# Threshold search: passing candidates counted by a sum over a known pattern, shifted into the next candidates

**Profiler page.** The page is one execution under the profiler, slowest core; times in us unless marked ns, Lnnn a source line. Parts: engine busy times, 40 slices in busy tenths (PEclk is TensorE's granted clock), DMA queues, the critical chain, the costliest instruction groups (busy, mean ns, idle before and its releaser), DMA issues.

```text
span 573.5 us, 8570 instructions
## 1 busy us (share of the span) xinstructions
PE 466.1 (81%) x2660; PEld 358.3 (62%) x2660; DVE 427.5 (75%) x1117; ACT 257.3 (45%) x404; POOL 191.1 (33%) x156
## 2 busy tenths in 40 slices
PE   1799999779999999994000079999999999999992
PEld 1688776554555545452000067798998989989892
DVE  5999998982144988989988878987667676676611
ACT  2799996664345568763452022423132132331300
POOL 3434446002354743752100026006144162351222
PEclk9999999999899999998555556999999999999998
DMA  8970000003036867966939903002021020110111
GB/s 284 305 256 0 0 0 1 1 1 91 19 70 118 137 186 156 216 159 145 251 117 369 420 32 94 0 1 75 10 66 47 29 74 20 56 56 19 38 38 37
DMA packets 33578, 57.27 MB, mean 100 GB/s; under 512 B 3206, under 2 KB 23948, under 8 KB 33420
## 3 DMA queue, kind: packets, MB, share of 16 engines
q1 hardware_dynamic: 20588, 37.93, 18.7%
q0 software_dynamic: 12960, 18.95, 16.7%
HBM read 33.13 MB, written 23.74 MB: 99 GB/s over the span
## 4 chain that ended last, share of the span: by engine, by line
PE 49%; DVE 28%; issue 9%; DMA 4%; ACT 3%; POOL 2%; DVEq 2%; SPq 1%; POOLq 0%; ACTq 0%
PE ps L1475 16%; PE ps L1467 14%; PE ps L1291 11%; DMA rows<-in_x 4%; DVE stats L793 3%; DVE vabs L862 3%; DVE ps L956 2%; DVE arena L979 2%; PE ps L1287 2%; PE ps L1447 1%; DVE arena L1072 1%; DVE arena L1075 1%; POOL out_tokens L526 1%; PE ps L1379 1%; POOL arena L498 1%
## 5 line engine op out<-in xcount | busy, mean ns | idle before, releaser
L521 POOL DMA_INDIRECT got<-token_table,idx_get x36 | 37.5, 1040 | 171.3 <-DVE res L1222 98.0
L716 ACT ACTIVATE act_out<-ps,b_s 128x512 f32<-128x512 f32 x72 | 49.6, 690 | 90.4 <-PE ps L1467 87.5
L1291 PE MATMUL ps<-wq_s,arena 128*128 128x256 f32 x288 | 85.2, 417 | 0.8 <-ACT arena L656 0.7
L1475 PE MATMUL ps<-w_hi,hid_hi 128*128 128x256 f32 x288 | 81.4, 283 | 0.0
L1475 PE MATMUL ps<-w_lo,hid_hi 128*128 128x256 f32 x288 | 80.8, 281 | 0.0
L1475 PE MATMUL ps<-w_hi,hid_lo 128*128 128x256 f32 x288 | 80.8, 280 | 0.0
L1291 PE MATMUL ps<-wv_s,arena 128*128 128x256 f32 x288 | 68.9, 388 | 0.0
L498 POOL TENSOR_TENSOR arena<-arena 128x512 f32<-128x512 f32 x36 | 47.4, 1407 | 61.9 <-ACT arena L648 61.9
L1467 PE MATMUL ps<-ln_hi,w_hi 128*128 128x512 f32 x144 | 57.9, 402 | 1.6 <-ACT act_out L716 0.8
L1291 PEld LDWEIGHTS ps<-wq_s,arena 128*128 128x128 f32 x288 | 49.6, 193 | 15.3 <-ACT arena L656 2.6
L1291 PEld LDWEIGHTS ps<-wv_s,arena 128*128 128x128 f32 x288 | 53.4, 193 | 7.8
(11 more groups left out here) (177 smaller groups left out, 895.3 us busy)
## 6 DMA issues: line engine op xcount, KB each, us to landing
token_table<-rows SPq DMA_DIRECT2D x18, 520.0 KB, 3.7
rows<-in_x SPq DMA_DIRECT2D x18, 512.0 KB, 5.2
rows<-in_x POOLq DMA_DIRECT2D x18, 512.0 KB, 7.4
out_tokens<-vabs SPq DMA_DIRECT2D x18, 512.0 KB, 13.6
arena<-in_inv_basis SPq DMA_DIRECT2D x18, 256.0 KB, 2.8
w_raw<-in_w SPq DMA_DIRECT2D x2, 1024.0 KB, 6.8
arena<-in_fwd_basis SPq DMA_DIRECT2D x1, 1242.0 KB, 6.7
got<-token_table,idx_get POOLq DMA_INDIRECT x36, 2.9
```

Of the source, the lines that this page charges most:

```text
L521: pool.indirect_dma_start(got[b][:, j, :], None, table[:, :], bass.IndirectOffsetOnAxis(idx_get[:, b, j:j + 1].bitcast(u32), 0)).then_inc( ...
L716: act.activation(act_out[:, t % 4, :], ps[:, 2 + t % 2, :], ACT.Gelu_apprx_tanh, bias=b1_s[:, t:t + 1]).then_inc(s5_gelu, 1)
L1291: ins = pe.matmul(o, lhs[:, h * CHUNK + j * P:h * CHUNK + (j + 1) * P], w[:, h, :], start=bias is None and h == 0, stop=h == HALVES - 1)
L1475: ins = pe.matmul(o, x[b][:, t, js], w[:, t, :], start=t == 0 and x is hid_hi and w is w2_hi, stop=last)
```

**Old kernel.**

| what | before |
|---|---|
| median of 3 runs | 575.7 us (573.03 to 577.39) |
| the profiled execution, its own time | 575.2 us |
| its span in the profile | 573.5 us |
| PE busy | 466.1 us (81%) |
| DVE busy | 427.5 us (75%) |
| granted TensorE clock, mean | 0.915 of full |
| chain that ended last | PE 49%, DVE 28%, issue 9%, DMA 4% |

**Task.**

```python
weights = (jnp.einsum('bsd,do->bso', x, wr) + br)[..., 0]
k = max(1, int(CAPACITY * s))
kk = k - 1 if k > 1 else 1
_, idx = jax.lax.top_k(weights, k)
sel_idx = idx[:, :kk]
sel = jnp.take_along_axis(x, sel_idx[:, :, None], axis=1)
h = jax.nn.gelu(jnp.einsum('bkd,dh->bkh', sel, w1) + b1)
y = jnp.einsum('bkh,hd->bkd', h, w2) + b2
y = y * jnp.take_along_axis(weights, sel_idx, axis=1)[..., None]
processed = jnp.zeros_like(x).at[batch_idx, sel_idx].set(y)
return processed + x
```

**Modification.** In the first ten rounds the three instructions that masked the candidates with the passes, took the largest, and merged it with the next digits are replaced. Each candidate's pass (0 or 1) now has 2^21 added and is summed over the seven columns by the same instruction's accumulator. The sum is 7 * 2^21 plus the count of passes, a float whose lowest bits are the count. A second instruction shifts its bit pattern into place and combines it by exclusive or with a tile `above`, which is made from the round's first candidate and a table that cancels the bits of 7 * 2^21. The last round is as before.

```diff
+COUNT_STEP = 2.0 ** 21
+COUNT_BITS = int(np.float32((CAND - 1) * COUNT_STEP).view(np.int32))
...
-                link(dve.tensor_scalar(passed[:, 1:n], total(n)[:, 1:n], target, -1.0, ALU.is_ge, ALU.mult))
-                link(dve.tensor_tensor(masked[:, 0:n], passed[:, 0:n], cand[r % 2][:, 0:n], ALU.bitwise_and))
-                link(dve.tensor_reduce(prefix.bitcast(f32), masked.bitcast(f32)[:, 0:n], AX.X, ALU.max))
                 if r + 1 < len(SHIFTS):
-                    link(dve.tensor_tensor(cand[(r + 1) % 2], prefix.broadcast_to([P, CAND]), ci[:, r + 1, :], ALU.bitwise_or))
+                    dve.tensor_tensor(above, cand[r % 2][:, 0:1].broadcast_to([P, CAND]), ci[:, r + 1, :], ALU.bitwise_xor)
+                    link(dve.scalar_tensor_tensor(over[:, 1:n], total(n)[:, 1:n], target, const("step").broadcast_to([P, n - 1]),
+                                                  ALU.is_ge, ALU.add, accum_out=digit))
+                    link(dve.scalar_tensor_tensor(cand[(r + 1) % 2], digit.bitcast(i32).broadcast_to([P, CAND]), SHIFTS[r], above,
+                                                  ALU.logical_shift_left, ALU.bitwise_xor))
+                else:
+                    link(dve.tensor_scalar(passed[:, 1:n], total(n)[:, 1:n], target, -1.0, ALU.is_ge, ALU.mult))
+                    link(dve.tensor_tensor(masked[:, 0:n], passed[:, 0:n], cand[r % 2][:, 0:n], ALU.bitwise_and))
+                    link(dve.tensor_reduce(prefix.bitcast(f32), masked.bitcast(f32)[:, 0:n], AX.X, ALU.max))
...
     digits = np.zeros((P, len(SHIFTS), CAND), np.int32)
     for r, s in enumerate(SHIFTS):
         digits[:, r, :] = [(j << s) if (s or j < 2) else 0 for j in range(CAND)]
+        if r > 0:
+            digits[:, r, :] ^= (np.int64(COUNT_BITS) << SHIFTS[r - 1]).astype(np.int32)
```

More of the change, by code:

```diff
@@ L93 @@
 at = 0
-for name, width in (("ident", P), ("last", 1), ("sel_0", P), ("sel_1", P), ("less_0", 2), ("less_1", 2), ("mask_b", 3), ("part", 1), ("magic", 1)):
+for name, width in (("ident", P), ("last", 1), ("sel_0", P), ("sel_1", P), ("less_0", 2), ("less_1", 2), ("mask_b", 3), ("part", 1), ("step", 1)):
     CF[name] = (at, at + width)
@@ L260, in layer_kernel @@
         prefix = words(832, 1, dt=i32)
+        over = words(876, CAND)
+        digit = words(884, 1)
+        above = words(888, CAND, dt=i32)
         cnt_f = words(840, CAND)
@@ L1578, in bases @@
     const[KEEP % P:, CF["last"][0]] = 1.0
-    const[:, CF["magic"][0]] = -MAGIC
+    const[:, CF["step"][0]] = COUNT_STEP
     digits = np.zeros((P, len(SHIFTS), CAND), np.int32)
```

**Forecast.** VectorE's single chain through the search bounds the kernel; four instructions at 0.85 us become two at 0.46 to 0.54, saving 0.31 to 0.39 us a round, 3.1 to 3.9 in ten. 575.7 less 3.5 gives 572.2 us, range 569.8 to 575.2.

**After the run.** Change in run time: -0.62%.

| | before | after |
|---|---|---|
| median, first comparison (8 runs each) | 574.07 us (572.57 to 581.66) | 571.04 us (568.61 to 577.91) |
| ratio after / before, with its 95% interval | | 0.9938 (0.9909 to 0.9966) |
| median, second comparison (29 and 12 runs) | 573.08 us | 571.20 us |
| ratio, second comparison | | 0.9946 (0.9912 to 0.9979) |
| the profiled execution, its own time | 575.2 us | 572.59 us |

The ratios compare the fast executions alone, without those over 1.5% above the kernel's fastest, and are no quotients of the medians, which take in all. By its ratio of 0.9938 the kernel lost 3.6 us of 574.07. The second comparison gives 3.1 us by its ratio and 1.9 us between the medians.

What follows compares the result with a forecast made beforehand.

Steps and rivals of the forecast that it cites:

- That the search is a chain and its savings reach the end whole: Search: one VectorE chain, broken only by a small matmul per round; 3.1 to 3.9 us saved in ten rounds.
- nothing else works towards the end of the kernel during the search: During the search: only VectorE's chain works towards the end, so what a round loses the whole kernel loses.
- the gather's data to be ready: Behind the search: the gather starts some 3.5 us earlier, its data ready, and the rest shifts as it stands.
- The accumulating instruction at 0.26 to 0.34 us: First instruction left per round, seven columns from PSUM: 0.26 to 0.34 us, from a 72-column one at 0.27.
- The shift at 0.20 us: Second instruction left per round, plain, on eight columns: 0.20 us, from 0.85 us over four instructions, 0.21 each.
- The exclusive or for nothing: Added instruction, between count and pass test: waits for no total, fits VectorE's idle 0.29 us, costs nothing.
- The way to the other side: Search rounds: late accumulator or unfitting exclusive or, together over 0.4 us a round; ten rounds about 1 us slower, 576.7 us.

**Why the prediction was right.**

The forecast was 572.2 us, 3.5 us or 0.6% less than the 575.7 then known, with 569.8 to 575.2 as range. Measured were 571.04 us and a ratio of 0.9938 (0.9909 to 0.9966), 3.6 us. The forecast time lies 1.2 us too high, mostly because its base, a median of three runs, lay 1.6 us over the 574.07 us measured for the same kernel beside the changed one.

**The main cause** is the length of one chain of small dependent instructions. Ahead of each next comparison VectorE ran four of them after the totals arrived, 0.85 us; now it runs two, 0.47 us. A round fell from 2.54 to 2.15 us, and from the first comparison to the use of the threshold 27.05 us became 23.17: 3.88 us less. Runs tie this to the end of the kernel: with four more such instructions in each of the ten rounds the median was 8.1 us over the changed kernel's, 0.20 us for each, one for one. With the exclusive or moved from its place beside the matmul into the chain the search took 2.0 us more in the trace, and the median was 1.9 us over the changed kernel's, which is within the scatter of the runs.

**That the search is a chain and its savings reach the end whole:** right at this size. The time from the use of the threshold to the end of the kernel was 251.09 us before and 251.17 after. It is not right at every size, and the forecast had no row for two of its premises. It said that nothing else works towards the end of the kernel during the search, but the stores of the stage before do: the program lets the gather start only when they have landed. It expected the gather's data to be ready; that held with about 3 us of room (the last store landed at about 332.7 us, the copy of the indices that waits for it starts at 336.05), which the forecast had not looked up: there it had luck. With the first four rounds replaced by a constant the search lost 8.6 us more and the kernel only 3.7 between medians, 2.6 between fastest runs: VectorE then waited 5.65 us for these stores. The forecast also read the gather as issued at 338.97 us; the row there is time in which the engine waited for nothing that the profile shows, and the gather begins at 339.82. Nothing in its sum hangs on that.

**The accumulating instruction at 0.26 to 0.34 us:** measured 0.27 to the start of the next, at the cheap end. The neighbour it was estimated from, 72 columns wide, also took 0.27.

**The shift at 0.20 us:** measured 0.20. Together 0.47, so the saving was 0.38 to 0.39 us a round where the sum had 0.35 in its middle; ten rounds gave 3.9 us instead of 3.5.

**The exclusive or for nothing, in the idle 0.29 us beside the matmul:** right. The count starts 0.97 us before the pass test in both kernels. VectorE's idle time there went from 0.29 to 0.21 us.

**The way to the other side,** a late accumulator or an exclusive or that doesn't fit, together over 0.4 us a round: neither showed, as the 0.27 us and the unchanged 0.97 us say.

What the forecast did not see is where the scatter comes from. The two profiled spans differ by 2.6 us, not by 3.9, and a reader could take the missing 1.2 us for a cost of the change. It arose in a stage ahead of the search, where TensorE ran 10.2 us at 1.2 GHz in the changed kernel's execution and 6.9 in that of the kernel before. With the changed kernel run again, unaltered, it was 17.1 us, and the search began another 3.97 us later. Compare the fastest run of each kernel instead: 572.54 us before, 568.61 after, 3.93 us apart, which is the search's 3.88 again. The profiled executions say the same: in one with no lower clock there (the kernel with four more small instructions a round) the first count of the weights started at 291.22 us. Taking what the others start later off their times leaves 572.6 us for the kernel before and 568.8 for each of the two executions of the one after. Whether the change also alters how often the clock falls, for instance by where its code lies, stays open: the runs within 0.7 us of each kernel's fastest were 17 of 29 for the kernel before and 4 of 12 for the one after in the second comparison, 4 of 8 and 3 of 8 in the first comparison, and nothing was tried that would tell this from chance. It could hide a part of the 3.9 us in a median, and the two ratios, 3.6 and 3.1 us, leave room for that.

The Trainium skill, page "VectorE: DVE Perf Modes", section "Rules for kernel authors", tells authors of chained VectorE operations to minimise the number of operations. The trace agrees: two operations fewer in the chain took 0.38 us off a round, and each one of eight columns costs 0.20 us from start to start, although it is busy for 0.17.

**What to carry to other kernels.**

In a search whose rounds depend on each other, count the dependent instructions between the arrival of one result and the next use, price them start to start from the rows, and move what depends on older data into an idle gap that the round has anyway, here beside the matmul. Before such a chain is cut further, look for what else its end must wait for: here the stores of the stage before leave about 3 us, and of a further cut of 8.6 us only 2.6 (fastest runs) to 3.7 (medians) reached the end. When spans of two profiled executions disagree with the sum, split them into ahead, changed stage and behind; identical code ahead that differs in length is no effect to explain by the change until it repeats.

**What the runs showed of the hardware.**

- An accumulator read is cheap on seven columns: 0.27 us from the start of the accumulating instruction to the start of the one that needs the sum, against 0.25 to 0.26 from the plain pass test to its successor before. Summing seven numbers by it thus cost 0.01 to 0.02 us, where the separate maximum cost an instruction of 0.20.
- The granted clock of TensorE fell to the lower level in the midst of steady work, for a time that differed from execution to execution. In 120 to 130 us TensorE was busy 7.9 of 10 us, in 130 to 140 us 9.0 to 9.1 of 10, at the clock 1.00, in four executions of three kernels; in the 20 us that followed it spent 0, 6.9, 10.2 and 17.1 us at 1.2 GHz. The count of the weights then began at 291.22, 293.79, 295.00 and 298.97 us: 0.37 to 0.45 us of delay for each microsecond at the lower level, counted from the execution without any; between the last two it is 0.58, so the price is not a fixed one. The Trainium skill, page "TensorE: Matmul & The Clock Gate", part 1, says that the point at which the clock changes level, seen there at a kernel's start, differs from run to run of one and the same kernel; the two executions of the changed kernel, 3.97 us apart, differ in the same way, here in the middle of the kernel, with 10.2 and 17.1 us at the lower level.
